# Fourteen head frequencies ahead of the softmax instead of eighteen, and the three program blocks in one

**Trace summary.** The page is one execution under the profiler, slowest core; times in us unless marked ns, Lnnn a source line. Parts: engine busy times, 40 slices in busy tenths (PEclk is TensorE's granted clock), DMA queues, the critical chain, the costliest instruction groups (busy, mean ns, idle before and its releaser), DMA issues. The chain is left out here.

```text
span 448.2 us, 11050 instructions; the slowest of 8 cores (438.5 to 448.2 us)
## 1 busy us (share of the span) xinstructions
PE 346.7 (77%) x4670; PEld 214.1 (48%) x4670; DVE 305.8 (68%) x644; ACT 162.0 (36%) x500; POOL 73.8 (16%) x43
## 2 busy tenths in 40 slices
PE   0589766566666568877686898999897978999887
PEld 0564333223333335544343775444564755777653
DVE  2669678635599885666628759952263667997886
ACT  3652111101111111222119416654552231656764
POOL 1000000000000009990076000006500000200003
PEclk9988678758888888899989888875787785888799
DMA  8999999999999999999910210651127000000004
GB/s 233 323 339 330 339 344 344 329 336 334 339 341 339 340 342 330 334 338 328 314 57 1 95 48 3 147 93 48 53 93 187 7 1 0 3 0 1 0 25 165
DMA packets 22273, 85.43 MB, mean 191 GB/s; under 512 B 1680, under 2 KB 10000, under 8 KB 13904
## 3 DMA queue, kind: packets, MB, share of 16 engines
q1 hardware_dynamic: 21136, 80.18, 54.6%
q10 hardware_dynamic: 1088, 4.54, 3.0%
HBM read 78.43 MB, written 6.29 MB: 189 GB/s over the span
## 5 line engine op out<-in xcount | busy, mean ns | idle before, releaser
L485 PE MATMUL banks<-bulk 128*32 128x256 f32 x1040 | 82.8, 442 | 59.4 <-ACT bulk L556 36.2
L292 POOL TENSOR_TENSOR bulk<-coef,cst 128x1024 f32<-128x1024 f32 x33 | 64.7, 1994 | 253.9 <-DVE coef L726 165.4
L556 ACT COPY bulk<-banks 64x128 f32<-64x128 f32 x130 | 35.1, 270 | 150.1 <-PE banks L466 149.3
L619 DVE TENSOR_TENSOR twin<-banks,cst 128x512 f32<-128x512 f32 x65 | 45.0, 692 | 56.9 <-PE banks L485 55.7
L485 PEld LDWEIGHTS banks<-bulk 128*32 128x32 f32 x1040 | 34.2, 120 | 90.3 <-ACT bulk L556 51.4
L622 DVE TENSOR_REDUCE mixed<-twin 128x64 f32<-128x512 f32 x65 | 67.5, 1039 | 2.2
L466 PE MATMUL banks<-cst,bulk 128*64 128x128 f32 x520 | 49.6, 321 | 1.0 <-DVE bulk L346 1.0
L466 PEld LDWEIGHTS banks<-cst,bulk 128*64 128x64 f32 x520 | 31.7, 154 | 33.0 <-issue 28.4
L822 PE MATMUL banks<-bulk 32*32 32x256 f32 x1056 | 36.3, 480 | 6.3 <-issue 4.4
L829 ACT COPY bulk<-banks 128x512 f32<-128x512 f32 x46 | 25.5, 587 | 27.9 <-PE banks L822 27.8
L829 DVE COPY bulk<-banks 128x512 f32<-128x512 f32 x20 | 13.8, 691 | 18.8 <-PE banks L822 18.8
(11 more groups left out here) (335 smaller groups left out, 506.7 us busy)
## 6 DMA issues: line engine op xcount, KB each, us to landing
bulk<-in_w SPq DMA_DIRECT2D x64, 1024.0 KB, 14.3
xs<-in_x SPq DMA_DIRECT2D x4, 512.0 KB, 8.3
g_d<-mixed ACTq DMA_DIRECT2D x4, 512.0 KB, 3.2
mixed<-g_d SPq DMA_DIRECT2D x4, 512.0 KB, 9.5
mix_d<-twin SPq DMA_DIRECT2D x8, 256.0 KB, 2.1
mixed<-mix_d SPq DMA_DIRECT2D x4, 512.0 KB, 8.5
out<-bulk SPq DMA_DIRECT2D x8, 256.0 KB, 2.1
bulk<-in_weights ACTq DMA_DIRECT2D x1, 1120.0 KB, 12.4
```

Source lines behind the costliest of these rows:

```text
L292: return nc.gpsimd.tensor_tensor(table_of(f).rearrange("p (m k) -> p m k", k=KQ), coef[:, f * 2 * NH:(f + 1) * 2 * NH].unsqueeze(2).broadc ...
L485: last = nc.tensor.matmul(bank[32 * q:32 * q + 32, b * KY * T:(b + 1) * KY * T], operands[:, at:at + 4 * KY], weights_of(j)[:, k * KY * T: ...
L556: last = nc.scalar.copy(x_tiles[rows, j % XTILES, :, f, :], spec_bank(j)[rows, 0:2 * PAIRS].rearrange("p (m a) -> p m a", a=2))
L619: tt(t.rearrange("p (s k o) -> p s k o", s=SETS, k=KY), ps[4 + j % 4].rearrange("p (s k o) -> p s k o", s=SETS, k=KY), K("own_ky").unsquee ...
```

**Old kernel.**

| what | before |
|---|---|
| time, median of 3 runs | 440.52 us (439.6 to 440.99) |
| span of the profiled execution, slowest core (core 2) | 448.2 us |
| spans of the 8 cores in it | 438.5 to 448.2 us |
| granted TensorE clock, mean, die 0 / die 1 | 0.812 / 0.838 |
| TensorE matmuls busy | 346.7 us (77%) |
| VectorE busy | 305.8 us (68%) |
| ScalarE busy | 162.0 us (36%) |
| GpSimd busy | 73.8 us (16%) |
| weight stream ends near | 227 us |
| `heads`, PE L822, 1056 matmuls | 36.3 us, 480 ns each |
| `attend`, PE L1266, 512 matmuls | 21.6 us, 341 ns each |
| TensorE clock in 40 slices (tenths) | 9988678758888888899989888875787785888799 |

**Computes.**

```python
xn = _inorm(xa, norm1_w, norm1_b)
k = _fno_layer(xn, Kcw, Ksw, Hs, Ws)
q = _fno_layer(xn, Qcw, Qsw, Hs, Ws)
v = _fno_layer(xn, Vcw, Vsw, H, W)
...
scores = jnp.einsum('bntk,bnsk->bnts', qf, kf) / (np.float32(np.sqrt(Hs * Ws)) * temperature)
p_attn = jax.nn.softmax(scores, axis=-1)
av = jnp.einsum('bnts,bnsk->bntk', p_attn, vf)
...
p = _fno_layer(av, Pcw, Psw, H, W)
a = _inorm(p + xa, attn_w, attn_b)
an = _inorm(a, norm2_w, norm2_b)
m = _fno_layer(an, m0cw, m0sw, H, W, inner_norm=True, act=True)
m = _fno_layer(m, m1cw, m1sw, H, W, inner_norm=True, act=False)
out = _inorm(m, mon_w, mon_b) + a
```

**Change tried.** All work from the second block on is moved into the first block (a plain indentation, left out below), so that both joints go. Frequencies 14 to 17 move from ahead of the softmax's end into the attention loop. The loop's first step is written out by itself: `attend(0)` waits only for the transposed probabilities and stands right behind head frequency 13, then come the small matmul of the mixing constant, heads 14 and 15, the first pass of `pixels`, and head 16. Steps 1 to 4 now do three head frequencies each in place of two, the pixel passes lie one in each of the steps 0 to 3, and one small matmul (on `mix_raw`) is gone. ScalarE copies both halves of frequencies 10 to 13; VectorE copies second halves from 14 on.

```diff
-EARLY_TABLES, BEHIND_MIX, SHARED_FROM, BEFORE_PROBS = 18, 26, 13, 18
+EARLY_TABLES, BEHIND_MIX, BEFORE_PROBS = 18, 26, 14
@@ three blocks become one
-        with nc.Block() as block:
@@ heads
+                    if 2 * f + half == 2 * BEFORE_PROBS:
+                        pe.wait_ge(h_dve, BEFORE_PROBS)
@@ TensorE, ahead of the loop
-                for f in range(9, SHARED_FROM + 1):
-                    heads(pe, f)
-                pe.wait_ge(mix_part, 1)
-                nc.tensor.matmul(ps[6][:, 128:128 + T], K("same_img"), mix_one[:, :], start=True, stop=True).then_inc(mix_part_ps, 1)
-                heads(pe, SHARED_FROM + 1)
-                pe.wait_ge(mix_raw_ready, 1)
-                nc.tensor.matmul(ps[6][:, 192:193], mix_raw[:, :], col[:, 1:2], start=True, stop=True)
-                pe.wait_ge(vec_wide, 1)
-                nc.tensor.matmul(ps[6][:, 224:224 + T], wide[0:32, 0:P], mix_one[0:32, :], start=True, stop=True).then_inc(const_ps, 1)
-                for f in range(SHARED_FROM + 2, BEFORE_PROBS):
+                for f in range(9, BEFORE_PROBS):
                     heads(pe, f)
@@ VectorE, softmax
-                link(nc.vector.transpose(probs[:, :], scores[:, :]))
-
+                nc.vector.transpose(probs[:, :], scores[:, :]).then_inc(shifted, 1)
+                dve.wait_ge(shifted, 2)
@@ GpSimd
+                pool.wait_ge(used, NPROD)
                 for f in range(BEHIND_MIX, MF):
@@ which head frequencies step m computes
-            return range(BEFORE_PROBS + 2 * m + (m > 0), min(BEFORE_PROBS + 2 * m + 3, MF))
+                return range(BEFORE_PROBS + min(3 * m, 2 * m + 5), BEFORE_PROBS + min(3 * m + 3, 2 * m + 7))
@@ TensorE, loop
+                def first_step(fs):
+
+                    pe.wait_ge(shifted, 2)
+                    attend(0)
+                    pe.wait_ge(mix_part, 1)
+                    nc.tensor.matmul(part_bank, K("same_img"), mix_one[:, :], start=True, stop=True).then_inc(mix_part_ps, 1)
+                    heads(pe, fs[0])
+                    heads(pe, fs[1])
+                    pe.wait_ge(vec_wide, 1)
+                    nc.tensor.matmul(const_bank, wide[0:32, 0:P], mix_one[0:32, :], start=True, stop=True).then_inc(const_ps, 1)
+                    pe.wait_ge(mix_ready, 1)
+                    pe.wait_ge(gt_in, 64)
+                    pe.wait_ge(h_act, BEFORE_PROBS)
+                    pixels(0)
+                    for f in fs[2:]:
+                        heads(pe, f)
-                pe.wait_ge(gt_in, 64)
-                pixels(0)
                 for m in range(LAST):
                     fs = late_heads(m)
+                    if m == 0:
+                        first_step(fs)
+                        continue
                     attend(m)
...
                     heads(pe, fs[0])
                     if m == 2:
                         pe.wait_ge(zero_done, 2)
-                    if m >= 1:
-                        by_mode(m - 1)
-                    if m < 3:
-                        pixels(m + 1)
-                    for f in fs[1:]:
+                    by_mode(m - 1)
+                    if m < 4:
+                        pixels(m)
+                    heads(pe, fs[1])
+                    if m == 1:
+                        first_column()
+                    for f in fs[2:]:
                         heads(pe, f)
-                    if m >= 1:
-                        turned(m - 1)
+                    turned(m - 1)
```

More of the change, by code:

```diff
@@ L752, in _ @@
                 sum_x(QUADS - 1)
[L755 to L830, removed]
-        with nc.Block() as block:
+            spare = lambda at, n: bulk[:, SPARE + at:SPARE + at + n]
+            spec_u, xn_u, low_v, low_u2, low_v2, common_l = (
+                spare(sum(SMALL_PARTS[:k]), n) for k, n in enumerate(SMALL_PARTS))
@@ new lines, in build @@
+            U3, XU3 = spec_u.rearrange("p (f t) -> p f t", t=T), xn_u.rearrange("p (t f) -> p f t", f=MF)
+            V3, LU3, LV3, O3 = (t.rearrange("p (f t) -> p f t", t=T) for t in (low_v, low_u2, low_v2, common_l))
+            gn, gn_t = mixed[:, 0:CW], mixed[:, 0:CW]
+            img = {n: keep("img_" + n, T) for n in ("mean", "var", "r", "tmp", "vec", "mix_const")}
+            wide = keep("wide", 2 * P)
+            col = keep("col", 4)
+            mix_t = keep("mix_t", P)
+            mix_raw, mix_one = keep("mix_raw", P), keep("mix_one", T)
@@ new lines, in build @@
+            dc_re, dc_im = keep("dc_re", 1), keep("dc_im", 1)
+            scores, work, probs = twin[:, 0:256], twin[:, 256:512], keep("probs", 256)
+            tiny = keep("tiny", 1)
+            com, red, vec8 = keep("com", T), keep("red", 16), keep("vec8", 16)
+            gab_scaled, shifts, m_row, img_rows = keep("gab_scaled", SIDES * MF), wide[:, 0:P], keep("m_row", SIDES * MF), keep("img_rows", 2 * T)
+            root_sum, shift_n = keep("root_sum", T), keep("shift_n", 1)
+            pq = area[:, 0:SIDES * NS].rearrange("y (s t f) -> y s t f", s=SIDES, f=MF)
@@ new lines, in build @@
+            prod = [area[:, k * 1024:(k + 1) * 1024] for k in range(PBUFS)]
+            cols2, grp2, var2, root2, scaled2, shifts_ready, m_row_ps, rows_ready = (
+                sem("s1_" + n) for n in ("cols", "grp", "var", "root", "scaled", "shifts_ready", "m_row_ps", "rows_ready"))
+            wave2_ps, wave2_sb, fwd_ps, u_sb, v_sb, g_ready, g_saved, gt_in = (
+                sem("s1_" + n) for n in ("wave_ps", "wave_sb", "fwd_ps", "u_sb", "v_sb", "g_ready", "g_saved", "gt_in"))
+            CHUNKS, CIMG = 4, T // 4
@@ new lines, in build @@
+            img_sums, r_ready, wide_ready, col_ps2, weighted, sym_ps = (
+                sem("s1_" + n) for n in ("img_sums", "r_ready", "wide_ready", "col_ps", "weighted", "sym_ps"))
+            made, used, com_ps, score_ps, shifted, exped = (
+                sem("s1_" + n) for n in ("made", "used", "com_ps", "score_ps", "shifted", "exped"))
+            com_sb, com_wide = sem("s1_com_sb"), sem("s1_com_wide")
+            mix_part, mix_part_ps, mix_raw_ready, vec_wide, const_ps, mix_ready, dcs, low_copied = (
+                sem("s1_" + n) for n in ("mix_part", "mix_part_ps", "mix_raw_ready", "vec_wide", "const_ps", "mix_ready", "dcs", "low_copied"))
@@ new lines, in build, with fwd_bank, product @@
+            part_bank, const_bank = ps[7][:, 0:T], ps[7][:, 96:96 + T]
+            PRODUCTS = [(c, j) for j in range(JT) for c in "ri"]
+            NPROD = len(PRODUCTS)
+            COM_AT = 4
+            def fwd_bank(c):
+                bank, at = ps[4 + c % 2], CIMG * MF
+                return (bank[:, 0:at].rearrange("p (t f) -> p f t", f=MF),
+                        bank[0:64, at:at + CIMG * 17].rearrange("p (t f) -> p f t", f=17))
+            def product(tensor_tensor, n, c, j):
+                src, g = (LU3, g_r) if c == "r" else (LV3, g_i)
+                by_head = g[:, :].rearrange("p (n j) -> p n j", j=JT)[:, :, j]
+                return tensor_tensor(prod[n % PBUFS].rearrange("p (n s) -> p n s", s=T), src[:, j, :].unsqueeze(1).broadcast_to([P, NH, T]),
+                                     by_head.unsqueeze(2).broadcast_to([P, NH, T]), ALU.mult)
@@ new lines, in build, with unit, heads @@
+            FG = (MF + 3) // 4
+            turned_u = keep("turned_u", FG * P)
+            tu_ps, tu_sb, h_ps, h_act, h_dve, p_ps = (sem("s2_" + n) for n in ("tu_ps", "tu_sb", "h_ps", "h_act", "h_dve", "p_ps"))
+            def unit(f, half):
+                return (2 * f + half) % 3 if f < BEFORE_PROBS else half
+            def heads(pe, f):
+                pe.wait_ge(diag_ready, f + 1)
+                for half in range(2):
+                    u = 2 * f + half - (3 if f < BEFORE_PROBS else 2)
+                    if u >= 0:
+                        pe.wait_ge((h_act, h_dve)[u % 2], u // 2 + 1)
+                    if 2 * f + half == 2 * BEFORE_PROBS:
+                        pe.wait_ge(h_dve, BEFORE_PROBS)
+                    for k, r in enumerate((2 * half, 2 * half + 1)):
+                        for q in range(Q):
+                            last = nc.tensor.matmul(ps[2 * unit(f, half) + k][32 * q:32 * q + 32, 0:256], XU3[32 * r:32 * r + 32, f, :],
+                                                    table_of(f)[32 * r:32 * r + 32, 256 * q:256 * q + 256], start=True, stop=True, tile_position=(32 * r, 32 * q))
+                    last.then_inc(h_ps, 1)
@@ L965, in _ @@
                 nc.scalar.activation(scores[:, :], scores[:, :], ACT.Exp).then_inc(exped, 1)
-                for f in range(10, SHARED_FROM):
+                for f in range(10, BEFORE_PROBS):
                     both_halves(f)
-                for f in range(SHARED_FROM, BEFORE_PROBS):
-                    copy_heads(act, nc.scalar.copy, f, 0, h_act)
             @block.vector
@@ L1085, in build @@
[L1085 to L1094, removed]
@@ L1095, in build @@
-        grp_prod, conv_sq = keep("grp_prod", 2 * P + T), coef[:, 0:NS]
```

(155 more changed lines are left out.)

90 lines of the change are left out of this document (19 added, 71 removed).

**Effect.** Run time went up by 2.0%.

The kernel after the change takes 448.71 us (448.03 to 449.49) beside 440.75 us before; the ratio is 1.0195, with a 95% interval of 1.0151 to 1.0239. In a second job it was 447.02 beside 440.80 us, ratio 1.0137 (1.0079 to 1.0196). Forecast was 435.0 us. In the trace read for the prediction the mean granted clock was 0.80 to 0.88 on every core, so the kernel before was profiled once more (first experiment).

A forecast was written before the change was run, and what follows sets the result against it. TensorE was taken to set the end from the second joint on. `attend(1)` 9.7 us earlier, less 3.1 and about 1.5 us given back, nets 5.1 us; with the first joint's 0.50 us, 5.6 us: 435.0 us, range 431.0 to 438.6 us.

The forecast's parts named there:

- the attention loop starts right behind the probabilities, so `attend(1)` comes 9.7 us earlier: Between head 13's end and `attend(1)`, 19.15 us were to shrink to an estimated 9.4 us, 9.7 us earlier.
- 4.6 us are given back later in the loop: Loop steps 1 to 4 each get one more head frequency, 3.1 us together; a second pixel pass adds about 1.5 us.
- the first joint costs 0.50 us on the path; the second one's 1.06 us is part of the stretch ahead of `attend(1)`: VectorE's 0.50 us idle behind the first joint all goes; the second's 1.06 us already counts in the 19.15 us before `attend(1)`.
- the later stages keep their length: Downstream, the mixing stages were expected to keep their length.
- The way named for the other side: Low clock through first loop steps, ScalarE's copies limiting three-head steps: some 9 us back, 444 us; slower had chance 0.07.

The follow-up runs named there:

- first experiment: The kernel before, unchanged, profiled again: seven of eight cores spanned 434.8 to 442.6 us, the eighth 446.5 us; granted clock 0.89 to 0.93.

**Why the prediction was wrong.**

**Main cause.** The change is slower (448.71 us against 440.75 us) because GpSimd's last seven weight tables, which had run behind the second joint (the end of a block, where every engine waits for all the others), now run beside VectorE's softmax and mixing constants. VectorE's operations with two operands in SBUF grow there from 0.27 to 0.43 us each to 0.97 to 2.01 us, and TensorE stands still for 4.9 to 5.1 us on every core, waiting for a copy that VectorE makes late. In a run that changed one line, so that GpSimd starts these tables only once VectorE has made the mixing constants ("tables held"), that wait was 0.4 us and the time 1.0006 of before instead of 1.0195 and, measured again, 1.0137. That is 1.3 to 1.9% (each uncertain by some 0.6 or 0.7 percentage points), or 6 to 8 us.

The Trainium skill, "SBUF — State Buffer", section "Who interferes with whom", has the rule: VectorE shares a pair of ports with GpSimd, and "Whoever issues first gets the shared pair for the whole instruction; the other **fully blocks**"; two SBUF inputs are enough against a GpSimd operation that reads SBUF, a `tensor_scalar` may take the pair too, and a `tensor_reduce` never does. The traces agree: one table takes 2.0 us, the last two operations with two operands in SBUF took 1.97 and 2.01 us, and a reduction in the same stretch kept its 0.42 us, as did an addition with one operand in PSUM. The ends agree too. Four tables took 7.95 us from 300.56 us on, so the first three end at about 302.5, 304.5 and 306.5 us (an estimate, by equal parts); VectorE's three operations there end at 302.71, 304.71 and 306.64 us. Of the `tensor_scalar` (0.27 to 2.01 us) the traces show the delay, not which mode it ran in.

Stage by stage, in us, over the eight cores of one profiled execution each. "Before" is the kernel before as profiled again; in "held, heads copied first" ScalarE also copies the head frequencies ahead of the pixel passes in steps 1 to 3. In the two rows of medians, differences of about 1 us can be scatter between executions.

| stage | before | after | tables held | held, heads copied first |
|---|---|---|---|---|
| layer-1 statistics to transposed probabilities, mean | 46.1 | 47.8 | 46.3 | 46.4 |
| transposed probabilities to `attend(1)`, median | 22.7 | 18.0 | 12.4 | 11.3 |
| `attend(1)` to the sums behind the loop, median | 43.2 | 52.6 | 52.1 | 50.6 |
| from there to the end, mean | 78.2 | 78.5 | 78.3 | 78.8 |

**The step that failed: the attention loop starts right behind the probabilities, so `attend(1)` comes 9.7 us earlier.** The forecast summed the TensorE instructions of that stretch to 9.4 us and took VectorE's and GpSimd's work for unchanged. `attend(1)` came 4.7 us earlier (22.7 to 18.0). With the tables held it came 10.3 us earlier (22.7 to 12.4), and `attend(0)` to `attend(1)` took 8.4 us where the sum had 9.4. So the arithmetic on TensorE was right to about 1 us, and what failed was the overlap with the other two engines. The diff shows it in one line: GpSimd now waits only for the last score product. The tables cost 5.6 us here and 1.5 us more within the softmax (47.8 against 46.3).

**Step: 4.6 us are given back later in the loop.** The term was too small by half: 9.4 us came back (43.2 to 52.6). The matmuls themselves are about 4.1 us. The rest is lower clock (0.78 to 0.93 granted in the four three-head steps of core 3, where before had 1.00) and about 2 us more idle time of TensorE. ScalarE's order makes a part of the waits: with its head copies ahead of the pixel copies, TensorE's waits for it in the loop fell from 2.4 to 3.6 us to 1.1 to 1.5 us. The time went from 1.0006 to 0.9955 of before, but the intervals overlap (0.9964 to 1.0048 and 0.9921 to 0.9989), so what that order costs is not shown. Why the clock falls more often in these steps was not isolated: with the waits shortened, 0.80 or 0.81 was still granted in step 3 on six of the eight cores. Another piece is small: two reductions of VectorE that had stood in step 5 now stand ahead of its last copy of attention sums, and the last stretch of the loop grew from 5.8 to 7.9 us while the one before shrank from 6.4 to 4.8 us (medians of eight cores).

**Step: the first joint costs 0.50 us on the path; the second one's 1.06 us is part of the stretch ahead of `attend(1)`.** Of the first, 0.50 us became 0.23 us, so only 0.3 us was saved: VectorE still waits 0.23 us there, for ScalarE's last square. In a run with the order of before but in one block, tables held, the removal of both joints took 0.3% off (ratio 0.9967, 0.9908 to 1.0027), which agrees with the sum but is not clear of no change. The second joint had also kept GpSimd's tables out of VectorE's way, and that was worth more than it cost.

**Step: the later stages keep their length.** They did: 78.2 and 78.5 us.

**The way named for the other side** was a low clock and ScalarE as the limit in three-head steps, at 444 us. That happened in part, some 5 us beyond the forecast, but by itself it only took the gain away: with the tables held the kernel was at 1.0006. It did not make the kernel slower.

So the sum is, by these stages: with the tables held, 10.3 us won ahead of `attend(1)` and 8.9 us given back in the loop (43.2 to 52.1) leave 1.4 us, too little to be seen in a ratio of 1.0006 (0.9964 to 1.0048). The new order by itself bought nothing that can be seen either: with the tables held in both, it took 442.64 us and the old order in one block 440.06 us, and the intervals of the two ratios overlap. In the change itself 4.7 us won, 9.4 us given back and 1.7 us more in the softmax stage (46.1 to 47.8) make 6.4 us lost, beside the 8.0 and 6.2 us measured. Of the miss by 13.7 us (448.71 against 435.0 us) the tables are about 7 us and the loop about 5 us.

**What to carry to other kernels.**

A joint between blocks is also an order between engines that have no data in common. Before it is taken away, list what each engine starts earlier without it, and hold GpSimd's elementwise work away from a chain of short VectorE operations on SBUF that other engines wait for. Here moving the start of seven such operations by 13.7 us was worth 1.3 to 1.9% of the time. When work moves into a pipelined loop, cost it with the clock and bank waits of that loop, not with its matmuls alone.

**What the runs showed of the hardware.**

A VectorE operation of 0.27 us on 32 partitions (a `tensor_scalar` whose factor is in SBUF as well) took 2.01 us beside a GpSimd operation, about the length of one whole table (2.0 us); GpSimd's own operations hardly changed (three in 6.28 us and four in 7.95 us, against six in 11.78 us in the kernel before, behind the second joint).

In one and the same kernel the eight cores of one execution differ by 11.7 us in span (434.8 to 446.5 us). Among the causes are waits of TensorE in the loop that no semaphore explains: 0.3 to 3.8 us long in the kernel before, differing from core to core, always in the middle of a head frequency in step 4 or 5. In the changed kernel they stand in step 5, in front of the same matmul on the seven cores that have one, and last 0.7 to 2.1 us. What they are was not tested. The time is that of the slowest core, so a stage is better compared by its median over the eight cores than by the page of the slowest one.
